# q, k, v and attention in one stage on chip; Wo joined with the last pass by tiles; expert w1 and half of w2 brought through a second buffer

### What is the reference?

```python
xn = layernorm(x)                                   # x: 4 x 4096 tokens of 2048
q, k, v = xn @ Wq.T, xn @ Wk.T, xn @ Wv.T           # 16 heads of 128; rope on q and k
keep = (pos_q - pos_k >= 0) & (pos_q - pos_k < 512)
a = softmax(where(keep, q @ k.T * 128**-0.5, min)) @ v
s = a @ Wo.T
h = relu(xn @ shared_w1[n])                         # n = 0, 1; 1408 wide
u = xn + sum_n h @ shared_w2[n]
scores = sigmoid(xn @ centroids.T) + bias           # 16 routed experts, the best 4 of each token
gating = the four scores, divided by their sum
u = u + sum_e gating[:, e] * (relu(xn @ w1[e] + b1[e]) @ w2[e] + b2[e])
out = x + s * silu(u)
```

### Which lines change?

The second and third stage become one. It goes by pairs of heads: ten slots of v for both heads, then nine slots of q and k for each. A slot is sixteen matmuls of 512 columns (v: 32 of 256) and is cut into quarters; the 16 query tiles ("units") of the head before are attached to quarters at fixed places, and each engine walks the same list of quarters. q, k and v of two heads (v of two pairs) stay on chip; only the head's output goes to DRAM (ao_d). Wo leaves this stage.

In the expert stage w1 of the next block lands in a second buffer (st1) and ScalarE copies it to the buffer that the matmuls read; the first two of w2's four pieces land in st2 and VectorE copies them. The other two pieces are loaded as before. The copies run for every block, and the weights of block 1 are always loaded. xnT, whose space the weights now hold, is reloaded during the last block.

In the last stage h of the shared w1 goes to DRAM (h_d). Then 64 units follow by token tile and output piece: each adds the four expert rows (gathered as 512-column pieces into 5 buffers instead of 1024-column pieces into 4), shared w2 (22 matmuls), Wo (16 matmuls), and writes the output. acc_d and s_d are gone.

```diff
...
-    qt_d = internal("qt_d", [NT * 128, H * 128], BF16)
-    kt_d = internal("kt_d", [NTA * 128, H * 128], BF16)
-    v_d = internal("v_d", [TK, D], BF16)
-    s_d = internal("s_d", [T, D], F32)
+    ao_d = internal("ao_d", [T, H * 128], BF16)
+    h_d = internal("h_d", [T, NFS * 128], BF16)
     xnr_d = internal("xnr_d", [T, D], BF16)
     xnt_d = internal("xnt_d", [4 * 128, DC * 512], BF16)
-    acc_d = internal("acc_d", [T, D], F32)
     y_d = internal("y_d", [NSLOT, D], F32)
...
+    mw = Space(nc, XO)
+    wb1 = [mw.put(f"wb1_{g}", [128, DC, 128 * (hi - lo)], BF16)
+           for g, (lo, hi) in enumerate(W1G)]
+    wb2 = [mw.put(f"wb2_{do}", [128, FCN, 512], BF16) for do in range(4)]
...
+        wqk = [m2.put(f"wqk{i}", [128, DC, 128], BF16) for i in range(2)]
+        wvb = [m2.put(f"wvb{i}", [128, DC, 256], BF16) for i in range(2)]
+        qTs = [m2.put(f"qTs{i}", [128, T], BF16) for i in range(2)]
+        kTs = [m2.put(f"kTs{i}", [128, TK], BF16) for i in range(2)]
+        vsb = [m2.put(f"vsb{i}", [128, NTA, 256], BF16) for i in range(2)]
...
+        def unit_at(u):
+            h, i = divmod(u, NT)
+            if h < H - 2:
+                return 4 * (VG + 9 + 14 * h) + 4 + 7 * i // 2
+            if h == H - 2:
+                return 4 * (VG + 9 + 14 * h) + 4 + 2 * i
+            return NQ + 4 + 2 * i
...
+            for q in range(QEND):
+                marks["q"] = q
+                if q in at_q:
+                    maximum(at_q[q])
+                if q - 2 in at_q:
+                    scale(at_q[q - 2])
+                s = q // 4 - 1
+                if 0 <= s < NSL and slot_of(s)[0] != "v":
+                    if q % 4 == 2:
+                        swapped(s)
+                    if q % 4 == 3:
+                        rotated(s)
...
+            for q in range(QEND):
+                if q - 7 in at_q:
+                    values(at_q[q - 7])
+                if q in at_q:
+                    scores(at_q[q])
+                if q - 4 in at_q:
+                    transposes(at_q[q - 4])
+                s = q // 4 - 1
+                if q % 4 == 1 and 0 <= s < NSL and slot_of(s)[0] != "v":
+                    swap(s)
...
+                if q < NQ:
+                    quarter(q // 4, q % 4)
...
+            g_.wait_ge(*L.at("e_mm", NSL))
+            g_.wait_ge(*L.at("e_xnt", 64))
+            g_.wait_ge(*L.at("r_wi", 1))
             for g in range(4):
                 i = g_.indirect_dma_start(
                     out=wb1[g][:].rearrange("p dc f -> p (dc f)"), out_offset=None, in_=w1t[g],
                     in_offset=bass.IndirectOffsetOnAxis(ap=widx[:, 0:1], axis=0),
                     bounds_check=last_row, oob_is_err=False)
                 L.inc(f"p5_w1d{g}", i, 16)
+            for do in range(3):
+                i = g_.indirect_dma_start(
+                    out=wb2[do][:].rearrange("p fc d -> p (fc d)"), out_offset=None,
+                    in_=w2t[do], in_offset=bass.IndirectOffsetOnAxis(ap=widx[:, 0:1], axis=0),
+                    bounds_check=last_row, oob_is_err=False)
+                L.inc(f"p5_w2d{do}", i, 16)
...
-            def project(w):
-                qt, i16 = divmod(w, 16)
-                do, q4 = divmod(i16, 4)
-                if w < 16 and q4 == 0:
-                    t.wait_ge(L.sem(f"a_wo{do}"), 16)
-                if i16 == 0:
-                    t.wait_ge(L.sem("a_aoe"), H * (qt + 1))
-                if q4 == 0 and w >= 4:
-                    t.wait_ge(L.sem("a_se"), w // 4)
-                for h2 in range(4 * q4, 4 * q4 + 4):
-                    i = t.matmul(psw[:], aoT[qt % 2][:, h2, :], wo_s[:, do, h2, :],
-                                 start=(h2 == 0), stop=(h2 == H - 1))
-                L.inc("a_wmm", i, 1)
...
+        m4 = Space(nc, XO + 90112)
+        st1 = [m4.put(f"st1_{g}", [128, DC, 128 * (hi - lo)], BF16)
+               for g, (lo, hi) in enumerate(W1G)]
+        st2 = [m4.put(f"st2_{do}", [128, FCN, 512], BF16) for do in range(2)]
...
+            def stage_w1(k):
+                for g in range(4):
+                    if k >= 2:
+                        g_.wait_ge(*L.at("p5_c1", 4 * (k - 2) + g + 1))
                     i = g_.indirect_dma_start(
-                        out=wb2[do][:].rearrange("p fc d -> p (fc d)"), out_offset=None,
-                        in_=w2t[do],
+                        out=st1[g][:].rearrange("p dc f -> p (dc f)"), out_offset=None,
+                        in_=w1t[g],
                         in_offset=bass.IndirectOffsetOnAxis(ap=widx[:, k:k + 1], axis=0),
                         bounds_check=last_row, oob_is_err=False)
-                    L.inc(f"p5_w2d{do}", i, 16)
+                    L.inc(f"p5_s1d{g}", i, 16)
+
+            def load_w2(k, do, dst, sem):
+                i = g_.indirect_dma_start(
+                    out=dst[:].rearrange("p fc d -> p (fc d)"), out_offset=None, in_=w2t[do],
+                    in_offset=bass.IndirectOffsetOnAxis(ap=widx[:, k:k + 1], axis=0),
+                    bounds_check=last_row, oob_is_err=False)
+                L.inc(sem, i, 16)
+
+            load_x(0)
+            load_w2(0, 3, wb2[3], "p5_w2d3")
+            load_x(1)
+            stage_w1(1)
+            for k in range(NBK):
+                if k + 1 < NBK:
+                    for do in range(2):
+                        if k >= 1:
+                            g_.wait_ge(*L.at("p5_c2", 2 * (k - 1) + do + 1))
+                        load_w2(k + 1, do, st2[do], f"p5_s2d{do}")
+                if k + 2 < NBK:
+                    load_x(k + 2)
+                    stage_w1(k + 2)
+                if k + 1 < NBK:
+                    for do in range(2, 4):
+                        g_.wait_ge(*L.at("p5_ymm", HB * (4 * k + do + 1)))
+                        load_w2(k + 1, do, wb2[do], f"p5_w2d{do}")
...
+                if k + 1 < NBK:
+                    for g in range(4):
+                        s.wait_ge(*L.at(f"p5_s1d{g}", 16 * (k + 1)))
+                        i = s.copy(out=wb1[g][:].rearrange("p dc f -> p (dc f)"),
+                                   in_=st1[g][:].rearrange("p dc f -> p (dc f)"))
+                        L.inc("p5_c1", i, 1)
...
+                    for do in range(2):
+                        v.wait_ge(*L.at(f"p5_s2d{do}", 16 * (k + 1)))
+                        i = v.tensor_copy(out=wb2[do][:].rearrange("p fc d -> p (fc d)"),
+                                          in_=st2[do][:].rearrange("p fc d -> p (fc d)"))
+                        L.inc("p5_c2", i, 1)
...
-                if k == NBK - 2:
+                if k == NBK - 1:
                     for g4 in range(4):
+                        if g4 == 0:
+                            sy.wait_ge(*L.at("p5_hmm", FCN * NBK))
+                        if g4 == 2:
+                            sy.wait_ge(*L.at("p5_ymm", HB * (4 * (NBK - 1) + 2)))
...
+                tile, do = divmod(n, 4)
                 for r in range(KR):
-                    z = KR * c + r
-                    if z >= NYB:
-                        g_.wait_ge(L.sem("f_cm"), z - NYB + 1)
+                    z = KR * n + r
+                    if z >= NY:
+                        g_.wait_ge(*L.at("f_cm", z - NY + 1))
                     i = g_.indirect_dma_start(
-                        out=yb[z % NYB][:], out_offset=None, in_=y_d,
+                        out=yb[z % NY][:], out_offset=None, in_=y_d,
                         in_offset=bass.IndirectOffsetOnAxis(ap=slot_i[:, r, tile:tile + 1], axis=0),
-                        element_offset=1024 * half)
-                    L.inc(f"f_y{z % NYB}", i, 16)
+                        element_offset=512 * do)
+                    L.inc(f"f_y{z % NY}", i, 16)
...
+            for do in range(4):
+                g_.wait_ge(*L.at("f_hmm", NS1 - 3 + do))
+                i = g_.dma_start(out=wos[do][:].rearrange("p h f -> p (h f)"),
+                                 in_=woh[do * 128:(do + 1) * 128, :])
+                L.inc(f"f_wo{do}", i, 16)
+                if do == 3:
                     for e in range(2):
-                        load_w2((w - NS1) // NT + 1, e)
+                        g_.wait_ge(*L.at(f"f_hst{e}", 16 * FCN))
+                    gather(0)
...
             for n in range(NS2):
-                do, tile = divmod(n, NT)
+                tile, do = divmod(n, 4)
                 if n >= 3:
-                    t.wait_ge(L.sem("f_a2"), n - 2)
-                for e in range(2):
-                    b = 2 * (do % 2) + e
-                    if tile == 0:
-                        t.wait_ge(L.sem(f"f_w2{b}"), 16 * (do // 2 + 1))
-                    if n == 0 and e == 0:
-                        t.wait_ge(L.sem("f_hev"), NS1)
-                    for fc in range(FCN):
-                        t.matmul(psy[n % 3][:], hS[:, e * FCN + fc, rows(tile)], w2s[b][:, fc, :],
-                                 start=(e == 0 and fc == 0), stop=False)
```

(187 more changed lines are left out.)

1091 lines of the change are left out of this document (438 added, 653 removed).

### What did one profiled run look like?

The page is one execution under the profiler, slowest core; times in us unless marked ns, Lnnn a source line. Parts: engine busy times, 40 slices in busy tenths (PEclk is TensorE's granted clock), DMA queues, the critical chain, the costliest instruction groups (busy, mean ns, idle before and its releaser), DMA issues.

```text
span 4495.5 us, 71325 instructions; the slowest of 8 cores (4449.4 to 4495.5 us)
## 1 busy us (share of the span) xinstructions
PE 4016.6 (89%) x26345; PEld 2389.0 (53%) x26658; DVE 1584.9 (35%) x2894; ACT 1064.3 (24%) x2055; POOL 678.1 (15%) x713
## 2 busy tenths in 40 slices
PE   5689999993899989989999999889999999995789
PEld 3334444442666656656666666566656664432333
DVE  5356853001677741111121111112111113343556
ACT  3223222112787741111111111011111111110112
POOL 2100000000000012222222222222222213331000
PEclk8899999996999999999999999999999999997899
DMA  7473332216422236669699696989672238999887
GB/s 211 104 172 67 66 69 47 67 48 155 119 91 77 91 77 145 152 157 192 170 204 215 158 204 162 184 192 202 158 155 76 85 141 229 247 260 205 206 196 211
DMA packets 264225, 670.51 MB, mean 149 GB/s; under 512 B 129200, under 2 KB 139824, under 8 KB 229586
## 3 DMA queue, kind: packets, MB, share of 16 engines
q0 software_dynamic: 99120, 367.12, 41.0%
q1 hardware_dynamic: 155554, 282.04, 19.7%
q10 hardware_dynamic: 9216, 16.78, 1.1%
HBM read 1427.97 MB, written 195.04 MB: 361 GB/s over the span
## 4 chain that ended last, share of the span: by engine, by line
PE 63%; DMA 26%; issue 3%; DVE 2%; another core or an unknown queue 2%; ACT 2%; DVEq 0%; SPq 0%; POOL 0%; ACTq 0%; POOLq 0%
PE psy L1197 16%; PE psh L1183 15%; DMA wb<-w2t,widx 12%; PE psq L778 10%; PE psq L816 6%; DMA yb<-y_d,slot_i 6%; PE psw L1030 4%; PE psz L1419 3%; DMA out<-u 2%; DMA u<-acc_d 1%; PE psx L1167 1%; PE pspt L1001 1%; PE pssc L283 1%; PE pss L983 1%
## 5 line engine op out<-in xcount | busy, mean ns | idle before, releaser
L1197 PE MATMUL psy<-wb,hT 128*128 128x512 bf16 x4042 | 921.6, 387 | 93.4 <-DMA wb<-w2t,widx 85.6
L1183 PE MATMUL psh<-xgT,wb 128*128 128x256 bf16 x8272 | 910.7, 273 | 0.9 <-DVE xgT L1226 0.9
L1183 PEld LDWEIGHTS psh<-xgT,wb 128*128 128x128 bf16 x8272 | 809.3, 98 | 104.7 <-issue 1.2
L1197 PEld LDWEIGHTS psy<-wb,hT 128*128 128x128 bf16 x4136 | 407.5, 100 | 594.0 <-issue 141.5
L1211 ACT ACTIVATE hT<-psh,b1r 128x256 bf16<-128x256 f32 x517 | 244.7, 473 | 1773.2 <-PE psh L1183 1773.2
L1240 DVE COPY ystg<-psy 128x512 f32<-128x512 f32 x376 | 260.2, 692 | 774.0 <-PE psy L1197 772.2
L778 PE MATMUL psq<-xnT,wbf 128*128 128x512 bf16 x2007 | 463.7, 382 | 22.2 <-DMA wbf<-wqh 20.1
L1226 DVE COPY xgT<-psx 128x1024 bf16<-128x1024 bf16 x188 | 121.4, 687 | 920.1 <-PE psx L1167 920.1
L1419 PE MATMUL psz<-w2s,hS 128*128 128x512 bf16 x1378 | 329.7, 394 | 92.5 <-DVE u L1493 52.2
L1059 DVE TENSOR_REDUCE negm<-pss 128x1 f32<-128x640 f32 x256 | 211.1, 824 | 376.2 <-PE pss L991 358.9
L1405 PE MATMUL psf<-xnT,w1s 128*128 128x512 bf16 x1380 | 313.8, 388 | 32.0 <-DMA w1s<-w1sh 30.5
(11 more groups left out here) (161 smaller groups left out, 3245.2 us busy)
## 6 DMA issues: line engine op xcount, KB each, us to landing
y_d<-ystg SPq DMA_DIRECT2D x94, 1024.0 KB, 4.3
xb<-x_own SPq DMA_DIRECT2D x16, 1024.0 KB, 9.2
s_d<-sst SPq DMA_DIRECT2D x64, 256.0 KB, 2.8
acc_d<-ast SPq DMA_DIRECT2D x32, 512.0 KB, 7.3
u<-x_own SPq DMA_DIRECT2D x64, 256.0 KB, 7.4
u<-acc_d SPq DMA_DIRECT2D x64, 256.0 KB, 7.9
u<-s_d SPq DMA_DIRECT2D x64, 256.0 KB, 9.6
out<-u ACTq DMA_DIRECT2D x64, 256.0 KB, 7.6
```

What stands on the lines that cost most here:

```text
L1183: i = t.matmul(psh[gh % 3][:, :BT], wb1[g][:, dc, (fc - lo) * 128:(fc - lo + 1) * 128], xgT[:, dc, :], start=(dc == 0), stop=(dc == DC - 1))
L1197: i = t.matmul(psy[gy % 3][:], hT[:, fc, hf * 128:(hf + 1) * 128], wb2[do][:, fc, :], start=(fc == 0), stop=(fc == FCN - 1))
```

### How long did it take before?

| | |
|---|---|
| time before, median of 3 | 4814.94 us (4489.8 to 5002.38) |
| the profiled execution | 4497.04 us |
| its span on the slowest core, core 0 | 4495.5 us |
| spans of the 8 cores | 4449.4 to 4495.5 us |
| mean granted clock, core 0 | 0.957 |
| PE busy | 4016.6 us (89%) |
| DVE busy | 1584.9 us (35%) |
| ACT busy | 1064.3 us (24%) |
| POOL busy | 678.1 us (15%) |
| DMA | 670.51 MB, mean 149 GB/s |
| HBM read, written | 1427.97 MB, 195.04 MB |
| chain that ended last | PE 63%, DMA 26%, issue 3%, DVE 2% |

### What was expected?

TensorE bounds most of the kernel, so only idle time can be won: 4495 - 75 - 100 + 60 - 40 = 4340 us, plus 30 for pacing: 4370 us, 8 times in 10 between 4250 and 4560 us.

### Faster or slower?

New time over old: 0.9888, so faster.

Against runs of the kernel before on the same chip, the changed kernel takes 0.9888 of the time (95% interval 0.9865 to 0.9912): 4432.6 to 4437.0 us in four executions, 4432.63 us in the profiled one. That is about 50 us, or 1.1%, less; 4370 us were forecast, 125 us less. The medians with every execution are 4522.38 and 4652.37 us: in many executions of either kernel one die is granted a lower clock, and those are left out of the ratio and of what follows.

What follows compares the result with a forecast made beforehand.

Steps and rivals of the forecast that it cites:

- The fused stage: Attention stretch, Wo's move aside: waits for k and q (most of 68.7 us) and 32.0 us at Wo go; net 75 us less.
- a last head without filler: End of the attention stretch: the last head has no projection matmuls to fill the softmax's latency; 25 us allowed.
- The added 30 us of pacing: Fused stage: engines pace each other quarter by quarter; 30 us added to the sum of 4340 us.
- The expert stage: Expert stretch, 128 us idle: w1 and half of w2 loaded about a block ahead, copies fitting beside matmuls; 100 us less.
- The last stages: Last stage: 60 us lost at its joints, about 40 us won in the 64 units.
- The joints: Last stage: xnT reloaded late, about 20 us; Wo's weights and first gathers queue behind each other, about 40 us.
- The units: Last stage, 64 units: five gathers in flight every 9 to 10 us give about 9.5 us each, 608 us in all.
- The strongest way to a slower kernel: Last stage: gathers take 12 us from buffer free to landing, so units do too; 160 us more, about 4530 us.

### Why was the prediction right about the sign and wrong about the size?

The change made the kernel 1.1% faster, where 2.8% (4370 us) was predicted. The main cause of the small gain is the fused stage: without Wo it was to be 45 us shorter and was 66 us longer, and 77 us of that are one order of issue. The load of the next pair's v weights stands in GpSimd's queue behind a load that waits for the pair's last k slot, so TensorE waits six times for 11 us and is granted less clock around each wait. With that load issued ahead, and nothing else changed, the stage went from 1297 to 1219 us and the kernel to 0.9671 of the time before (0.9638 to 0.9705), from 0.9888.

**The fused stage (predicted: waits for k, q and Wo go, 75 us; 25 us for a last head without filler counted in; 30 us added for engines that pace each other).** This is the step that failed. The old waits did go. Two new losses were in the diff: the order of issue above (77 us), which had no term, and the last head, put at 25 us. From the last projection matmul to the first expert matmul it took 87 to 90 us, with TensorE busy 36 of 90 us at a granted clock of 0.52. Its tiles took 3.01 us each, and 24 us went in waits for output stores that share the DMA engines with the expert weights. The Trainium skill (DMA: Bandwidth & Descriptors, Issuing engines are not separate DMA queues) says that DMAs from the scalar, sync and gpsimd engines run on the same 16 DMA engines and interleave. The trace agrees: the store issued by SyncE took up to 37.6 us beside GpSimd's loads, 2.0 us otherwise. With the last two groups of outputs in buffers of their own, one of the two waits went (8.5 us) and the stage took 11 us less; the rest of the last head is read from the trace and not tested.

The added 30 us of pacing were of the right kind: with the v load early, TensorE still has 79 waits for ScalarE and VectorE ahead of the last head, none over 1.4 us and some 40 us together (13.5 of them for a table of the routing). Without Wo the mended stage is 1219 us against 1231 before and 1186 forecast. The last head, with 54 us idle where 25 were counted, would account for most of the 33 us that are missing; no run shows it.

**The start of the stage (no term).** It came 10 us later, 200 us against 190: the first matmul waited 28 us for a mask table queued after three weight loads, where it had waited 20 us for its weights. No run changed that order.

**The expert stage (predicted: 100 us less).** Measured: 73 us less on the mean of the cores. The mechanism was right: the loss at changes of expert fell from 113 to 19 us per core. The term that was missing is the opening, 31 us instead of 9, because block 1's weights are always loaded again; on three cores, where block 2 needs another expert, 44 to 61 us were lost there. With no load for block 1 and a forced one for block 2 the three cores got 35 to 59 us back and the stage took 1969 us on the mean instead of 1989, but the kernel gained only 27 us: the two cores that became the slowest still loaded as many bytes as ever, one block later. What the opening costs with no forced load at all is open. Without the second buffers the kernel took 0.9983 of the time before (0.9936 to 1.0030), 55 us more than the changed kernel. The copies cost nothing on the path: ScalarE's are 886 us of busy time, and a block takes 40.9 us with them and without.

**The last stages (predicted: 20 us more, Wo aside; 60 at the joints, 40 won).** Measured: 71 us less. The joints had the right size, 56 us, though not for the reasons given: 45 us until the stored h was back on chip and 11 us at the start of shared w1. The units took 8.62 us instead of 9.5, which is 56 us, and TensorE never waits between them. The forecast had put their matmuls at some 600 us; w2 and Wo are 549 us (317.3 and 231.5). The half-width gathers land in 5.4 us, where the full-width ones took 9.7, so five buffers keep up; how much of that is the width and how much the quieter DMA (share 0.75 in this stretch, 0.84 to 0.95 before) no run separates. The sum also counted only 61 idle us of the old last stages, the part from 4100 us on. TensorE's waits there were 121 us in all: 52.2 for VectorE's last pass, 38.7 for w2 and 30.5 for w1.

**The strongest way to a slower kernel** was units of 12 us, each gather taking 12 us from free buffer to landing. The gathers landed in 5.4 us after issue, and the danger was elsewhere.

By its terms, in the order above, the prediction was off by +111, +10, +27 and -91 us. They sum to 57 us because the last has the other sign, and that is partly luck.

### What carries over to other kernels?

When one engine issues all loads in program order, go through its list of waits as well as through the buffers: a load whose buffer is free is still late if the one ahead of it waits for the consumer's last step. When stages are fused, cost the last unit, which has no filler: it runs at its latency, at a lower granted clock, and against the next stage's prefetch. And on several cores with data-dependent work, a stall taken off one core is worth only the distance to the next slowest, so read it core by core before pricing it. Read there, too, whether the edit took the work away on every core or only moved it.

### What did the runs show of the hardware?

Six waits of TensorE of 11 us each, 66.5 us in all, cost more than themselves: without them the stage was 77 us shorter. At one of them the granted clock was 0.68 in the 12 us around it and 0.96 in the 36 us that followed. In the last head, with PE busy 9.76 and 11.01 us in two windows of 29 us, it was 0.50 (1.2 GHz) in both. A store of 128 KB in 256-byte pieces that lands in 2.0 us took up to 37.6 us beside seven weight loads from another engine's queue. VectorE copies 128x5632 bf16 on chip in 1.6 us and ScalarE 128x6144 in 5.3 us, beside a DMA share of 0.79 over the stage, and a block of 264 matmuls took 40.9 us with the copies and without.
